# A recurrent layer with an expert layer beside it: the expert products of twelve tiles in pairs, seven half-size products for eight

**Profile.** How to read it: one execution, slowest core, us unless ns; L and a number is a source line. 1 busy time by engine, 2 the same in 40 slices (tenths; PEclk the granted TensorE clock), 3 DMA queues, 4 the chain that set the end, 5 groups by cost and what they waited for, 6 DMA issues and landing times.

```text
span 1106.0 us, 61034 instructions
## 1 busy us (share of the span) xinstructions
PE 1091.3 (99%) x26860; PEld 883.0 (80%) x26860; DVE 837.2 (76%) x4531; ACT 409.3 (37%) x1626; POOL 7.2 (1%) x31
## 2 busy tenths in 40 slices
PE   8999999999999999999999999999999999999997
PEld 6778888888888888888888887888888888888652
DVE  5777777777777777777777777777777777776886
ACT  1333333343333343333333433333433433434450
POOL 2000000000000000000000000000000000000000
PEclk9999999999999999999999999999999999999999
DMA  6311110001111110010000000000000000000238
GB/s 253 79 32 22 23 22 16 16 17 22 23 22 23 23 23 8 17 23 13 14 13 14 13 12 5 14 13 13 13 13 13 12 5 13 4 3 4 79 105 278
DMA packets 80302, 36.78 MB, mean 33 GB/s; under 512 B 70035, under 2 KB 70035, under 8 KB 80038
## 3 DMA queue, kind: packets, MB, share of 16 engines
q1 hardware_dynamic: 77696, 28.66, 10.7%
q10 hardware_dynamic: 2342, 4.24, 1.2%
HBM read 24.49 MB, written 8.39 MB: 30 GB/s over the span
## 4 chain that ended last, share of the span: by engine, by line
PE 95%; DVE 2%; DMA 1%; SPq 0%; issue 0%; ACT 0%; DVEq 0%
PE gates L623 60%; PE gates L560 26%; PE ffn_ps L666 5%; PE gates L666 4%; DMA whh<-in_L_cond_W_hh 1%; PE log_ps L680 1%; DVE wih L997 0%; SPq L305 0%; PE log_ps L749 0%; DVE u L865 0%; DVE tok L1133 0%; ACT th L433 0%; SPq L308 0%; DVE zT L872 0%; DVE tok L890 0%
## 5 line engine op out<-in xcount | busy, mean ns | idle before, releaser
L623 PE MATMUL gates<-whh,tok 128*16 128x192 f32 x16384 | 713.4, 326 | 4.0 <-DVE tok L890 2.5
L623 PEld LDWEIGHTS gates<-whh,tok 128*16 128x16 f32 x16384 | 553.8, 123 | 114.9 <-DVE tok L890 4.8
L433 ACT ACTIVATE th<-gates 128x128 f32<-128x128 f32 x512 | 140.0, 273 | 339.0 <-PE gates L623 339.0
L865 DVE SCALAR_TENSOR_TENSOR u<-th,gates 128x64 f32<-128x64 f32 x512 | 113.5, 222 | 192.3 <-ACT th L433 192.3
L438 ACT ACTIVATE n_t<-v 128x64 f32<-128x64 f32 x512 | 131.6, 257 | 277.9 <-DVE v L869 277.9
L560 PE MATMUL gates<-wih,xS 128*32 128x192 f32 x3024 | 145.9, 326 | 0.0
L881 DVE STREAM_TRANSPOSE nT<-n_t 128x64 f32<-128x64 f32 x512 | 123.7, 242 | 0.0
L872 DVE STREAM_TRANSPOSE zT<-th 128x64 f32<-128x64 f32 x512 | 121.9, 238 | 0.0
L869 DVE SCALAR_TENSOR_TENSOR v<-u,gates 128x64 f32<-128x64 f32 x512 | 113.1, 221 | 8.8
L890 DVE SCALAR_TENSOR_TENSOR tok<-new_n,z_h 128x32 f32<-128x32 f32 x512 | 110.2, 215 | 8.7
L560 PEld LDWEIGHTS gates<-wih,xS 128*32 128x32 f32 x3024 | 98.1, 110 | 23.1
(11 more groups left out here) (146 smaller groups left out, 533.7 us busy)
## 6 DMA issues: line engine op xcount, KB each, us to landing
x_in<-in_x SPq DMA_DIRECT2D x248, 32.0 KB, 2.2
xs<-in_x SPq DMA_DIRECT2D x16, 256.0 KB, 3.6
out<-tok SPq DMA_DIRECT2D x16, 256.0 KB, 3.8
out<-tok ACTq DMA_DIRECT2D x16, 256.0 KB, 3.9
wih<-in_L_cond_W_ih SPq DMA_DIRECT2D x4, 768.0 KB, 7.0
whh<-in_L_cond_W_hh SPq DMA_DIRECT2D x4, 768.0 KB, 13.7
whh<-in_x SPq DMA_DIRECT2D x12, 256.0 KB, 3.3
we<-in_L_ffn_expert_w SPq DMA_DIRECT2D x4, 256.0 KB, 2.7
```

The source lines that it names most:

```text
L433: nc.scalar.activation(th[a][:, :, :].rearrange("p g c -> p (g c)"), gates[t // S % PAIRS][a][:, R_:HN], ACT.Tanh, scale=0.5).then_inc(th_ ...
L623: mm = nc.tensor.matmul(gates[t // S % PAIRS][a][Q * j:Q * j + rows, R_:GC].rearrange("b (g k c) -> b g k c", g=G, k=KH), columns, by_tile ...
L865: V.scalar_tensor_tensor(u[a][:, :], th[a][:, 0, :], 1.0, ps[a][:, HN:GC], ALU.add, ALU.mult).then_inc(u_ready[a], 1)
```

**Starting point.**

| what | value |
|---|---|
| time, median of three | 1108.04 us |
| the profiled execution's own time | 1108.13 us |
| its span | 1106.0 us |
| TensorE busy | 1091.3 us, 99% |
| VectorE busy | 837.2 us, 76% |
| ScalarE busy | 409.3 us, 37% |
| chain that ended last, by engine | TensorE 95%, VectorE 2% |
| chain, recurrent product (L623) | 60% |
| chain, input products (L560) | 26% |
| chain, expert units (L666) | 9% |
| VectorE addition of 128 columns (L813), of 192 (L823) | 284 ns, 359 ns |
| TensorE's wait ahead of the last two weight products (L782) | 1.28 us |
| TensorE clock granted | 0.997 of full speed |

**Task.**

```python
def cell(h, x):
    gi = x @ W_ih + b_ih
    gh = h @ W_hh + b_hh
    i_r, i_z, i_n = jnp.split(gi, 3, axis=-1)
    h_r, h_z, h_n = jnp.split(gh, 3, axis=-1)
    r, z = jax.nn.sigmoid(i_r + h_r), jax.nn.sigmoid(i_z + h_z)
    n = jnp.tanh(i_n + r * h_n)
    return (1.0 - z) * n + z * h

S = jax.nn.softmax(xf @ router_w + router_b, axis=-1)     # xf: all states, [4096, 512]
G, idx = jax.lax.top_k(S.T, k)                            # k = 4096 / 16
out = jnp.einsum('ekh,hd->ekd', xf[idx], expert_w) + expert_b
y = jnp.zeros((bs, h)).at[idx.reshape(-1)].add((G[..., None] * out).reshape(-1, h))
return x + y
```

**Patch.** The twelve tiles of the loop are taken in six pairs. Four half-tiles of states and four quarters of the expert weights are multiplied as a two-by-two block product with seven products instead of eight. A pair takes 28 units in ten slots of 3 or 2, one slot in each step with t % 4 == 2 from step 18 on except steps 26 and 30; the last three slots fall at the loop's end. VectorE makes the sums of weights once (steps 12 to 15) and the sums of states for each pair, and adds halves of PSUM to halves of the tiles; ScalarE copies and presets halves. The sums live in 7 of the 16 buffers into which the input was loaded early, so those 7 loads follow in the search. The units of the last steps, of the softmax and around the ties are counted anew, and the output order is moved.

```diff
-    XS = 16
+    XS, EARLY_XS = 16, 9
-    PORTIONS = [4, 3, 3, 3, 3]
-    TURN = GROUP * len(PORTIONS)
+    SLOTS = [3] * 8 + [2] * 2
+    PAIR_STEPS = GROUP * len(SLOTS)
+    def slot_step(i):
+        return FIRST + GROUP * i if i < 2 else FIRST + GROUP * (i + 2)
+    PAIR_FIRST = slot_step(2) - 2 * GROUP
+    SLOTS_AT = {slot_step(i): i for i in range(IN_LOOP // 2 * len(SLOTS)) if slot_step(i) < T - GROUP}
+    LATE_SLOTS = range(len(SLOTS_AT), IN_LOOP // 2 * len(SLOTS))
-    LAST_UNITS, SOFTMAX_UNITS, ROUND_UNITS = [3, 6, 6, 6], 21, 10
-    BEYOND_UNITS, TIE_UNITS = [[7, 5], [7, 4]], 8
+    LAST_UNITS, SOFTMAX_UNITS, ROUND_UNITS = [3, 3, 6, 6], 17, 10
+    BEYOND_UNITS, TIE_UNITS = [[7, 5], [8, 6]], [8, 6]
-    PSUM_PLACES = [0, 1, 2, 3, 4, 7, 12, 16, 21, 26, 31]
+    PSUM_PLACES = [0, 1, 2, 4, 8, 13, 17, 21, 26, 30, 31]
...
 # ScalarE
+            def pair_step(pair, at):
+                first, second = tile(2 * pair), tile(2 * pair + 1)
+                done = pair * len(SLOTS)
+                if at == 7:
+                    act.wait_ge(slot_done, done + 2)
+                    act.wait_ge(log_done, (2 * pair + 1) // QUAD + 1)
+                    act.wait_ge(tok_summed, (pair + 1) * 4)
+                    take_half(first[:, D // 2:D], left)
+                if at == 11:
+                    act.wait_ge(half_added, pair * 3 + 1)
+                    preset_right(be_more)
+                if at == 13:
+                    act.wait_ge(slot_done, done + 4)
+                    act.wait_ge(half_taken, pair * 4 + 1)
+                    take_half(first[:, D // 2:D], left)
+                if at == 21:
+                    act.wait_ge(slot_done, done + 6)
+                    take_half(second[:, D // 2:D], right)
+                if at == 37:
+                    finish_pair(pair)
+                    act.wait_ge(half_taken, (pair + 1) * 4)
+                    preset_left()
+                    act.wait_ge(half_added, pair * 3 + 3)
+                    preset_right(zeros16[:, 0:D // 2])
...
 # TensorE
+            def pair_slot(i):
+                pair, at = divmod(i, len(SLOTS))
+                first, second = tile(2 * pair), tile(2 * pair + 1)
+                a11, a12, a22 = first[:, D // 2:D], first[:, 0:D // 2], second[:, 0:D // 2]
+                b11, b21, b22 = we[:, KH:K, 0:D // 2], we[:, 0:KH, 0:D // 2], we[:, 0:KH, D // 2:D]
+                s1, s2, s3, s4 = (tok_sums[:, c, :] for c in range(4))
+                t1, t2, t3, t4 = (we_sums[:, c, :, :] for c in range(4))
+                factors = [(a11, b11), (a12, b21), (s2, t2), (s1, t1), (s3, t3), (s4, b22), (a22, t4)]
...
+                for u in range(sum(SLOTS[:at]), sum(SLOTS[:at + 1])):
+                    p, k, quarter = u // 4, u % 4 // 2, u % 2
+                    rows, columns = factors[p]
+                    cols = slice(quarter * P, (quarter + 1) * P)
+                    for j in range(J):
+                        mm = nc.tensor.matmul((right if p % 2 else left)[Q * j:Q * (j + 1), cols],
+                                              rows[:, k * P + Q * j:k * P + Q * (j + 1)], columns[:, k, cols],
+                                              start=False, stop=(k == KH - 1), skip_group_check=True)
+                mm.then_inc(slot_done, 1)
...
                 products(t)
+                if t in SLOTS_AT:
+                    pair_slot(SLOTS_AT[t])
+                if t == T - GROUP + 1:
+                    pair_slot(LATE_SLOTS[0])
                 if t >= T - GROUP:
                     expert(LAST_UNITS[t % GROUP])
-                elif t >= FIRST and t % GROUP == FIRST % GROUP:
-                    expert(PORTIONS[(t - FIRST) // GROUP % len(PORTIONS)])
             expert(2)
             router(NT // QUAD - 1)
+            for i in LATE_SLOTS[1:]:
+                pair_slot(i)
             expert(SOFTMAX_UNITS)
...
-            expert(TIE_UNITS, widest=4)
             for i, g in enumerate(QUARTERS):
+                if i % 2 == 0:
+                    expert(TIE_UNITS[i // 2], widest=4)
                 pe.wait_ge(chosen_ready, i + 1)
...
 # VectorE
+            def pair_step(pair, at):
+                first, second = tile(2 * pair), tile(2 * pair + 1)
+                done = pair * len(SLOTS)
+                last = pair == IN_LOOP // 2 - 1
+                if at == 10:
+                    add_half(first[:, 0:D // 2], first[:, D // 2:D], right, done + 3, pair * 4 + 1)
+                if at == (25 if last else 26):
+                    add_half(second[:, D // 2:D], second[:, D // 2:D], left, done + 7, pair * 4 + 3)
+                if at == (28 if last else 29):
+                    add_half(first[:, D // 2:D], first[:, D // 2:D], right, done + 8, pair * 4 + 2)
...
+                if TT + 4 <= t < TT + 8:
+                    sum_we(t - TT - 4)
+                pair, at = divmod(t - PAIR_FIRST, PAIR_STEPS)
+                if 0 <= pair < IN_LOOP // 2:
+                    pair_step(pair, at)
+                if pair + 1 < IN_LOOP // 2 and PAIR_STEPS - 6 <= at < PAIR_STEPS - 2:
+                    sum_tok(pair + 1, at - PAIR_STEPS + 6)
```

More of the change, by code:

```diff
@@ L145, in gru_expert_choice_kernel @@
         xs = sb("xs", [P, XS, D])
+        we_sums = xs[:, XS - 4:XS, :].rearrange("p i (k c) -> p i k c", k=KH)
+        tok_sums = xs[:, XS - 6:XS - 4, :].rearrange("p i (two c) -> p (i two) c", two=2)
+        be_more = xs[:, XS - 7, 0:D // 2]
         def xs_tile(n):
@@ L209, in gru_expert_choice_kernel @@
         cnt_beyond_ps = [gates[1][1][:, 2 * SEG + NG * NI:2 * SEG + NG * NI + 1], log_ps[:, 0, 3:4]]
+        left, right = ffn_ps[:, 0:D // 2], ffn_ps[:, D // 2:D]
         def bank(n):
-            return ffn_ps if n < IN_LOOP else ffn_ring[(n - IN_LOOP) % BANKS]
+            return ffn_ring[(n - IN_LOOP) % BANKS]
         wih_loaded = [sem(f"wih_loaded{kc}") for kc in range(K)]
@@ L263, in gru_expert_choice_kernel @@
         half_h_ready = sem("half_h_ready")
+        we_summed = sem("we_summed")
+        be_ready = sem("be_ready")
+        tok_summed = sem("tok_summed")
+        left_preset = sem("left_preset")
+        right_preset = sem("right_preset")
+        slot_done = sem("slot_done")
+        half_taken = sem("half_taken")
+        half_added = sem("half_added")
         ffn_preset = sem("ffn_preset")
@@ L334, in _ @@
                         sp.dma_start(we[:, k, :], expert_w[k * P:(k + 1) * P, :]).then_inc(ffn_w_loaded, 16)
-                if n - 2 < XS:
+                if n - 2 < EARLY_XS:
                     load_xs(n - 2)
             sp.wait_ge(gh_done[1], T)
-            for n in range(XS, NT):
-                if n > XS:
-                    sp.wait_ge(cnt_all, n - XS)
+            rounds = UPPER_ROUNDS + LOWER_ROUNDS
+            for i, n in enumerate([*range(XS, NT), *range(EARLY_XS, XS)]):
+                if i:
+                    sp.wait_ge(cnt_all, 1 + (i - 1) * rounds // (NT - EARLY_XS - 1))
+                if n == EARLY_XS:
+                    sp.wait_ge(half_taken, IN_LOOP // 2 * 4)
                 load_xs(n)
@@ L440, in preset_ffn @@
             def preset_ffn(n):
-                earlier = [m for m in range(min(n, IN_PSUM)) if bank(m) is bank(n)]
+                earlier = [m for m in range(IN_LOOP, min(n, IN_PSUM)) if bank(m) is bank(n)]
                 if earlier:
-                    act.wait_ge(ffn_stored, earlier[-1] + 1)
+                    act.wait_ge(ffn_stored, earlier[-1] - IN_LOOP + 1)
                 nc.scalar.activation(bank(n)[:, :], be[:, :], ACT.Copy).then_inc(ffn_preset, 1)
             def store_ffn(n):
-                act.wait_ge(ffn_done, n + 1)
+                act.wait_ge(ffn_done, n - IN_LOOP + 1)
@@ L449, in store_ffn, with take_half, preset_left, preset_right @@
                 act.wait_ge(log_done, n // QUAD + 1)
                 nc.scalar.activation(tile(n), bank(n)[:, :], ACT.Copy).then_inc(ffn_stored, 1)
+            def take_half(out_, half):
+                nc.scalar.activation(out_, half, ACT.Copy).then_inc(half_taken, 1)
+            def preset_left():
+                nc.scalar.activation(left, be[:, 0:D // 2], ACT.Copy).then_inc(left_preset, 1)
+            def preset_right(of):
+                nc.scalar.activation(right, of, ACT.Copy).then_inc(right_preset, 1)
@@ new lines, in finish_pair @@
+            def finish_pair(pair):
+                act.wait_ge(slot_done, (pair + 1) * len(SLOTS))
+                take_half(tile(2 * pair + 1)[:, 0:D // 2], left)
+            def pair_step(pair, at):
[22 more added lines that the diff above has]
+                    preset_right(zeros16[:, 0:D // 2])
@@ L483, in _ @@
                     exp_scores(t // (2 * QUAD * TT) - 1)
[L484 to L490, removed]
+                if t == FIRST - 2:
+                    act.wait_ge(be_ready, 1)
+                    preset_left()
+                    preset_right(zeros16[:, 0:D // 2])
+                pair, at = divmod(t - PAIR_FIRST, PAIR_STEPS)
```

(82 more changed lines are left out.)

**After the run.** Run time stayed within half a per cent, down by 0.44%.

The kernel takes 1103.27 us (median of four, 1102.89 to 1103.42) against 1108.09 us: ratio 0.9956, 95% interval 0.9944 to 0.9968, 4.8 us faster. The profiled execution's span fell from 1106.0 to 1100.3 us, by 5.7. The profiled execution's own time exceeds its span by 2.13 us before and by 3.12 us after, so about one microsecond of the span's gain is not in the time.

The account below looks back on a forecast made before the run. The prediction took TensorE and the chain making the next state as nearly tied in the 256-step loop. It summed 1108.0 - 2.65 - 0.7 + 0.5 = 1105.2 us, range 1103.9 to 1107.2.

Parts of the forecast that it names:

- Twelve four-unit steps, 0.22 us each: In the loop: three expert units a step are free, a fourth is paid; removing 12 four-unit steps saves 2.65 us.
- Units moved from behind the weights into waits, 0.7 us: At the end: 113 units instead of 119 behind the weights save 1.28 us, net 0.85, counted as 0.7.
- The allowance for the stores: At the end: the net 0.85 us gain was counted as 0.7, since stores still have to drain.
- VectorE's additions delay some steps by 0.5 us in all: Some 47 new VectorE operations: the weights' sums and a few steps with softmax work overrun, allowed 0.5 us.
- the comparison with the gap: In loop steps: VectorE idles 0.60 us after two small additions, which holds one 256-column addition estimated at 0.42 us.
- Stores still have to drain: At the kernel's end: the reason for counting 0.7 us instead of net 0.85; the output order got no term.

**Why the direction was right and the size was not.**

The change made the kernel 4.8 us faster, where 2.9 had been forecast (1105.2 us, range 1103.9 to 1107.2); 1103.27 lies below the range. There are two main causes: twelve steps of the loop lost their fourth expert unit, which is worth 2.65 us, and the new output order keeps the DMA engines at work from the first stores on, which is worth 1.5 to 2.0 us. The second was not in the forecast. By stretches of the profiled spans:

| stretch | forecast, us | measured, us |
|---|---|---|
| ahead of the first full step (27.63 to 27.36 us), where the change does nothing; all six kernels lie between 27.34 and 27.64 us | 0 | -0.27 |
| loop: 995.85 to 992.94 us | -2.65 + 0.5 | -2.91 |
| last step to the start of the last addition: 76.70 to 75.94 us | -0.7 | -0.76 |
| start of the last addition to the end: 5.82 to 4.06 us | 0 | -1.76 |
| sum | -2.85 | -5.70 |

**Twelve four-unit steps, 0.22 us each: right.** A step with four units took 4.13 us, one with three 3.90 us. With the same number of units as after the change, but 18 steps of four, the loop was 3.67 us longer (0.20 a step) and the kernel 3.47 us slower (1106.74 us). The kernel before, capped at three units by leaving out one unit in sixteen, had a loop 2.65 us shorter. So the seven products for eight do not pay by doing less work: a step with two units or none starts the next one 3.82 us later, but that one then takes 3.97 us, and the two take 7.79 us, where a step of three units and the next take 7.81. They pay because twelve tiles now fit into steps of at most three units.

**Units moved from behind the weights into waits, 0.7 us: nearly the measured 0.76 us, but by errors that cancel.** The forecast took six units fewer behind the weights (119 to 113, 1.28 us), 0.43 us of delay ahead of them, and 0.15 us off for draining stores. By the code, the loop's ordinary steps held 189 units before the change and not 188, so only 118 stood behind the weights, and five went. The trace bears this out: from the last weight product to the last addition it shows 25.41 us before and 24.34 us after, 0.215 us a unit with 118 and 113 units, and so a gain of 1.07 us. From the last step to that product the time grew by 0.31 us (51.29 to 51.60 us). The allowance for the stores belonged behind the last addition.

**VectorE's additions delay some steps by 0.5 us in all: wrong, they cost nothing measurable.** The lengths estimated for them held (0.42 us for 256 columns, 0.68 to 0.69 for 512). What failed was the comparison with the gap: the 0.60 us that VectorE idled had been read in a step that already held two small additions, whereas the new ones also go to steps with one, which idle about 0.86 us; and additions in a row start some 0.08 us before the listed end of the one ahead. Two rows of VectorE's timeline show it (idle before, releaser): the first is from the kernel before, in a step with one addition of 128 columns; the second from the kernel after, where one of 256 columns follows it:

```profile
608.28 0.22 DVE L865 SCALAR_TENSOR_TENSOR u<-th,gates 128x64 f32<-128x64 f32 x1 [0.86 <-ACT th L433]
```

```profile
103.60 0.22 DVE L985 SCALAR_TENSOR_TENSOR u<-th,gates 128x64 f32<-128x64 f32 x1 [0.53 <-ACT th L463]
```

Even the step with three additions (128, 256 and 512 columns) met the next tanh without delay. From the first full step on, no step of the kernel after is longer than 3.92 us except those right behind a light one, with two units or none (up to 3.98), and the seven with a product for the softmax scores (up to 4.78). The kernel before, capped at three units and without any of these additions, has 3.91, 3.98 and 4.78 us up to the loop's last two steps.

**"Stores still have to drain", with nothing for the output order: this is the step that failed most.** The drain was taken as a constant, and the moved output order, though part of the diff, had no term. But in the old order the first five places, and the eighth, went to tiles that VectorE reads from PSUM, the memory that TensorE writes, and TensorE had yet to finish some of them. VectorE waited for them 2.68 and 1.36 us, and from 1077 to 1083 us the DMA engines were 0.61 busy and moved 183 GB/s. The last seven additions then came back to back, the DMA engines were full at about 350 GB/s until 1103 us, and the last store landed behind a backlog, 5.82 us after the last addition began. In the new order finished tiles stand between the first ones, and the two last places both go to tiles that TensorE makes last. The DMA engines are full from 1077 us on, and VectorE idles 2.68 us ahead of its last addition, so that no store is added and the backlog shrinks: the engines' share is 1.00 from 1096 to 1097 us and 0.54 in the next microsecond, and the end comes 4.06 us after the last addition began. One changed line showed this both ways: the new order alone made the kernel before 1.98 us faster (1106.10 us), and the old order alone made the kernel after 1.54 us slower (1104.81 us), with the last addition in its place each time, within 0.02 us counted from the first full step. The forecast less these 1.54 us and the 0.5 us for VectorE would be 1103.2 us. That this is so near 1103.27 is partly luck: of the span's gain, 0.27 us lie ahead of the loop, where nothing was changed, and about one microsecond is not in the time.

The Trainium skill's page "DMA: Bandwidth & Descriptors", section "Issuing engines are not separate DMA queues", says that transfers started by different engines run on the same 16 DMA engines. The trace after the change fits this: half of the stores are issued by the sync engine and half by ScalarE, their two queues took 40.3% and 40.8% of the 16 engines' time from 1069 to 1101 us, and together they moved 328 to 352 GB/s at full share. No run stored from one issuer alone, so what the second adds to the rate is not shown.

**What stays open.** The time fell about one microsecond less than the span. In every execution whose span is on record the time exceeds the span by 2.1 to 2.2 us in the kernel before and in both of its variants, and by 2.4 to 3.1 us in the kernel after and in its two variants. The output order alone did not do this, since the kernel before with the new order stayed at 2.1 to 2.2 us. No run isolated what lies outside the span.

**What to carry to other kernels.**

Where one engine's work and a dependent chain are nearly tied, find the load per step that is free, and deal work out up to it: here work taken below that load returned next to nothing (7.79 us for two steps against 7.81), and one unit above it was paid in full (0.22 us). At the end of a kernel, order the outputs so that finished ones go first and between those still being made, and keep the last ones to be made for the last places with nothing queued ahead of them. In a forecast, give every changed line a term, an order of outputs too, and take the counts of work from the code. Read the DMA share in short stretches from the first store to the end, since a pause early and a full share late mean a backlog that the last store must wait for.

**What the runs showed of the hardware that was not expected.**

Stores of 256 KB from two issuing engines moved 318 to 363 GB/s over stretches of 6 us in which the DMA engines were full (share 0.98 to 1.04). The Trainium skill's page "DMA: Bandwidth & Descriptors", section "Where 436 GB/s comes from", puts the limit of one core's share of HBM at about 358 GB/s. All stretches but one lie below that figure; one, in the kernel before capped at three units a step, moved 363 GB/s from 1095 to 1101 us, so these runs do not show it as a firm limit, nor what sets the rate.

Independent VectorE additions overlap at their ends: one of 128 columns listed with 0.28 us was followed by the next after 0.20 us, and one of 256 columns with 0.42 us after 0.34 us. A sum of listed durations therefore overstates what a row of them takes, here by about 0.08 us each.
